# ln_g and ln_b applied to a tile's transposed rows, and W1 of a tile's expert fetched by DMA within SBUF

## The chip, the core and the metric

The kernel runs on one core of one Trainium2 chip. The metric is the device time of one execution in microseconds. Float32 data is used throughout; "fp32r" below is the form of float32 that TensorE multiplies in one pass.

## The reference, cut to what matters

```python
# x: 4096 tokens of 128; adj: 4096 x 4096, some 0.2% of it ones
x = x + relu(softmax(where(adj > 0, leaky(left[:, None] + right[None, :]), -inf)) @ layernorm(x))
# then a mixture of 8 experts, each token goes to its 2 best
xt = layernorm(x)
logits = xt @ Wr + br                     # top 2 experts and their weights
xn = layernorm(xt)
xe = xn * ln_g[e] + ln_b[e]
h = gelu(xe @ W1[e] + b1[e])              # 128 -> 512
y = h @ W2[e] + b2[e]                     # 512 -> 128
x = x + sum over the two experts of weight * y
```

## The kernel before

**Graph stage.** The 4096 rows of `adj` are taken in 8 groups of 512. Each group is read in 8 pieces of 1 MB into a ring of four (`adj_ring`); ScalarE turns a piece into bytes (line 597), TensorE transposes it (line 1285), VectorE makes a block of weights out of mask, row and column terms (line 1107, 32 blocks `b` a group), and TensorE adds up four 128x129 products per block (line 1301). The work on the sums of the group before (normalise, route, compute slots, send rows to `routed_rows` in DRAM) is hung between the blocks by tables of block numbers, on each engine its own.

In groups 3 to 6 TensorE also does `fold` (line 1339) behind blocks 21 and 22, for two experts per group: four products of W1 with that expert's `ln_b`, one column each, which VectorE adds to `b1` (`fold_b1`). ScalarE then multiplies that expert's W1 by `ln_g` (`scale_w1`, line 678), writes its high part `w1_high` in fp32r (`high_w1`, line 684), and GpSimd leaves the low part in `wide` (`low_w1`, line 544). So both halves of W1 lie in SBUF with `ln_g` folded in.

**Expert stage.** The routed rows are worked in 39 tiles of 256 rows that belong to one expert each. Which expert and which rows a tile has stands in `table`, computed on VectorE: the first 16 entries inside the last group, the others during steps 8 to 12. For tile q the steps are:

- SP loads the tile's rows (`rows_in`, line 392, ring of four `tile_rows`), once VectorE has copied destinations and gates out of tile q-4 (`info`).
- TensorE turns them (`rows_T`, line 1348), into the one PSUM buffer `psX`.
- ScalarE writes their high part `tile_T_high` (`turn_out`, line 741), VectorE the low part (`low_part`, line 1162).
- VectorE copies the two 128x512 parts of W1 of the tile's expert into `w_of_tile` (`fetch_w1`, lines 1156 and 1157), two slots.
- TensorE does `up` (line 1362, 12 matmuls), ScalarE `gelu` (line 749, four pieces), TensorE `down` (line 1403), VectorE adds b2 (`out_y`, line 1178), ScalarE multiplies by the gate (`gate`, line 756), GpSimd sends the rows out (`send`, line 581).

The order on each engine is written by hand. In step q, TensorE does `rows_T(q+2)`, `up(q+1)`, `down(q)`. ScalarE does `gelu(q)`, `turn_out(q+2)`, `gate(q-1)`. VectorE does `info(q)`, `out_y(q-1)`, `fetch_w1(q+2)`, `low_part(q+2)`. What is left of the last group's routing is put ahead of certain steps on each engine (`between`): on VectorE moments at steps 1 and 3, logits to chosen experts at 5, tokens at 6, slots at 7, the tile table at 8 to 12; on ScalarE the copy of the transposed rows at step 4 (`post_T`) and an exponential at step 6 (`post_exp`, which changes the function table and back); on TensorE the router product at step 4 (line 1316). SP writes eight blocks of padding rows to DRAM ahead of the rows of tiles 12, 13 and 14 (`pads`, line 376). The steps 0 to 15 are written out, the others run in loops of eight.

## Time and profile before

| | |
|---|---|
| median of 3 runs | 465.8 us (465.7 to 467.87) |
| the profiled execution | 466.1 us |
| its span | 463.9 us |
| mean granted TensorE clock | 0.967 |
| TensorE busy (matmul) | 427.1 us, 92% |
| VectorE / ScalarE / GpSimd busy | 340.8 / 303.9 / 240.6 us |

The graph stage ends at about 305 us from the span's start, the last `down` at about 444 us. The profile is read from TensorE, which is busy nearly throughout: first the chain of work that ended last, then TensorE's own row of instructions in time with the waits in brackets, then the engines on which it waits.

### The profile page before, as it was taken

How to read it: one execution, taken by the hardware profiler on the slowest of the kernel's cores; microseconds unless marked ns; L12 is line 12 of the kernel's file. 1: busy time of each engine (PE TensorE's matmuls, PEld its weight loads, DVE VectorE, ACT ScalarE, POOL GpSimd, SP SyncE). 2: the span in 40 equal slices, each digit the busy share in tenths (PEclk: the TensorE clock that was granted, in tenths of full speed). 3: DMA queues.
4: the chain of work that ended last, by engine and by line, in shares of the span. 5: the costliest groups of instructions: out<-in, count | busy, mean ns of one | idle time of the engine just before them, and what ended most of it. 6: DMA issues, size and time to landing. Idle time of an engine off the chain costs nothing.

```text
span 463.9 us, 11645 instructions
## 1 busy us (share of the span) xinstructions
PE 427.1 (92%) x3736; PEld 423.3 (91%) x3737; DVE 340.8 (73%) x1048; ACT 303.9 (66%) x585; POOL 240.6 (52%) x435
## 2 busy tenths in 40 slices
PE   2689999999999999999999999999998999999940
PEld 1679999999999999999999999999998999999940
DVE  0999889799787687688788799788775545545562
ACT  1269984964775965794984973347975777777730
POOL 4136213164266064464464464468378887676670
PEclk9769999999999999999999999999998999999995
DMA  7999999999897899788887860213154333223746
GB/s 240 401 386 355 341 379 256 370 347 356 273 311 245 273 331 350 265 235 292 272 246 278 272 211 19 47 45 84 50 143 124 92 88 90 77 75 86 249 156 232
DMA packets 62966, 103.69 MB, mean 224 GB/s; under 512 B 6464, under 2 KB 20448, under 8 KB 62912
## 3 DMA queue, kind: packets, MB, share of 16 engines
q1 hardware_dynamic: 57344, 92.94, 61.7%
q0 software_dynamic: 4848, 9.94, 6.4%
q8 instruction: 29, 0.48, 0.4%
q10 hardware_dynamic: 720, 0.13, 0.2%
q14 instruction: 25, 0.20, 0.1%
HBM read 89.51 MB, written 13.48 MB: 222 GB/s over the span
## 4 chain that ended last, share of the span: by engine, by line
PE 82%; DVE 5%; DMA 4%; issue 2%; ACT 2%; SPq 2%; POOL 2%; ACTq 0%; DVEq 0%; POOLq 0%
PE psum L1301 48%; PE psum L1403 13%; PE psum L1362 10%; PE psum L1285 6%; DVE products L828 2%; PE psum L1348 2%; DMA w_left_right<-in_L_gnn_w_left 2%; PE psum L1316 1%; PE psum L1339 1%; DMA adj_ring<-results 1%; POOL results L581 1%; SPq L376 1%; PE psum L1310 1%; DMA tile_rows<-routed_rows 1%; ACT x_norm_aug L672 1%
## 5 line engine op out<-in xcount | busy, mean ns | idle before, releaser
L1301 PE MATMUL psum<-x_norm_aug,p_buf 128*128 128x129 f32 x2048 | 247.1, 277 | 0.3 <-DVE p_buf L1107 0.3
L1301 PEld LDWEIGHTS psum<-x_norm_aug,p_buf 128*128 128x128 f32 x2048 | 237.4, 193 | 0.7 <-DVE p_buf L1107 0.6
L1107 DVE SCALAR_TENSOR_TENSOR p_buf<-beta_row,right_weight,psum 128x512 f32<-128x512 f32 x256 | 186.2, 743 | 26.3 <-PE psum L1301 20.6
L597 ACT ACTIVATE mask_ring<-adj_ring 128x1024 uint8<-128x1024 f32 x126 | 123.8, 1044 | 2.7 <-DMA adj_ring<-in_adj 2.7
L581 POOL DMA_INDIRECT results<-y_out,tile_dest x78 | 78.6, 1007 | 20.1 <-issue 17.2
L1403 PE MATMUL psum<-wide,hidden_T 128*128 x624 | 77.6, 278 | 1.0 <-ACT hidden_T L749 0.9
L1403 PEld LDWEIGHTS psum<-wide,hidden_T 128*128 128x128 f32 x624 | 74.3, 195 | 1.6 <-issue 1.6
L503 POOL DMA_INDIRECT routed_rows<-payload,slot x64 | 63.6, 994 | 19.0 <-issue 18.6
L749 ACT ACTIVATE hidden_T<-psum,ln_and_b_columns 128x256 f32<-128x256 f32 x156 | 61.3, 477 | 16.0 <-PE psum L1362 15.6
L1362 PE MATMUL psum<-tile_T_high,w_of_tile 128*128 128x256 f32 x312 | 64.9, 291 | 0.0
L1362 PEld LDWEIGHTS psum<-tile_T_high,w_of_tile 128*128 128x128 f32 x312 | 50.6, 188 | 0.0
L492 POOL TENSOR_TENSOR held_pool<-held_pool 128x1 f32<-128x1 f32 x47 | 12.7, 269 | 70.3 <-DVE slot L928 56.1
L1178 DVE TENSOR_TENSOR y_biased<-psum,b_row 128x256 f32<-128x256 f32 x39 | 16.5, 423 | 40.5 <-PE psum L1403 37.2
L647 ACT ACTIVATE y<-x_rows,post_mean_scratch 128x128 f32<-128x128 f32 x28 | 11.6, 483 | 49.9 <-POOL post_mean_scratch L472 49.9
L1362 PE MATMUL psum<-tile_T_low,w_of_tile 128*128 128x256 f32 x156 | 43.7, 280 | 0.0
L1285 PE MATMUL psum<-ident,mask_ring 128*128 128x128 f32 x256 | 39.5, 278 | 2.2 <-ACT mask_ring L597 2.0
L1285 PEld LDWEIGHTS psum<-ident,mask_ring 128*128 128x128 f32 x256 | 30.6, 144 | 3.1 <-ACT mask_ring L597 2.6
L756 ACT ACTIVATE y_out<-y_biased,tile_gate 128x128 f32<-128x128 f32 x78 | 27.1, 395 | 8.2 <-DVE y_biased L1178 8.0
L1362 PEld LDWEIGHTS psum<-tile_T_low,w_of_tile 128*128 128x128 f32 x156 | 29.6, 190 | 0.0
L1156 DVE CAST w_of_tile<-w_high 128x512 fp32r x39 | 17.2, 440 | 15.0 <-issue 13.4
L457 POOL TENSOR_TENSOR post_mean_scratch<-post_stats 128x4 f32<-128x4 f32 x14 | 2.8, 201 | 48.2 <-DVE hold L884 31.2
L741 ACT ACTIVATE tile_T_high<-psum 128x256 fp32r<-128x256 f32 x39 | 15.1, 387 | 18.4 <-PE psum L1348 18.3
(206 smaller groups left out, 420.5 us busy)
## 6 DMA issues: line engine op xcount, KB each, us to landing
adj_ring<-in_adj SPq DMA_DIRECT2D x64, 1024.0 KB, 9.4
tile_rows<-routed_rows SPq DMA_DIRECT2D x39, 130.0 KB
wide<-in_L_gnn_context SPq DMA_DIRECT2D x8, 512.0 KB, 9.0
x_rows<-in_x SPq DMA_DIRECT2D x4, 512.0 KB, 12.5
wide<-in_L_ffn_W SPq DMA_DIRECT2D x1, 2048.0 KB, 15.1
x_norm_aug<-results SPq DMA_DIRECT2D x4, 512.0 KB, 6.0
left_row<-left_rows SPq DMA_DIRECT2D x7, 256.0 KB, 8.8
results<-y_out,tile_dest POOLq DMA_INDIRECT x78
```

What stands on the lines that cost most here:

```text
L503: pool.indirect_dma_start(out=routed_rows, out_offset=bass.IndirectOffsetOnAxis(ap=slot[:, i, k:k + 1], axis=0), in_=pay[:, i, k], in_offs ...
L581: pool.indirect_dma_start(out=results, out_offset=bass.IndirectOffsetOnAxis(ap=dq[:, q, a:a + 1], axis=0), in_=yo[:, q, a], in_offset=None ...
L597: last = nc.scalar.activation(mring[:, n % RING, at], ring[:, n % RING, at], ACT.Sign)
L749: last = nc.scalar.activation(hT[:, q % 2, j], ps[:, psH + 2 * ((q + 1) % 2) + j // 2, (j % 2) * TR:(j % 2 + 1) * TR], ACT.Gelu, bias=b1c[ ...
L756: last = nc.scalar.activation(yo[:, q, a], yb[:, q % 2, a], ACT.Copy, scale=gq[:, q, a:a + 1])
L1107: nc.vector.scalar_tensor_tensor(pbuf[:, b % DEEP], beta_row[:, g % 2], wv[:, b:b + 1], turned_mask(b), ALU.max, ALU.mult).then_inc(masked, 1)
L1156: nc.vector.tensor_copy(w1e[:, q % 2, 0], w1_hi[:, bass.ds(e * H, H)])
L1178: nc.vector.tensor_tensor(yb[:, q % 2], ps[:, psY[q % 2], 0:2 * D].rearrange("p (a d) -> p a d", a=2), b2_row[:, bass.ds(e * D, D)].unsque ...
L1285: last = nc.tensor.transpose(ps[:, TURN + n % RING, i * P:(i + 1) * P], mring[:, n % RING, i].bitcast(FP32), ident[:])
L1301: last = nc.tensor.matmul(at, pbuf[:, b % DEEP, i * P:(i + 1) * P], xh[:, b], start=(b == 0 and i % 2 == 0), stop=(b == NB - 1), skip_grou ...
L1362: last = nc.tensor.matmul(at, w1e[:, q % 2, part, j * P:(j + 1) * P], rows[:, q % 2], start=(n == 0), stop=(n == 2))
L1403: last = nc.tensor.matmul(ps[:, psY[q % 2], a * D:(a + 1) * D], hT[:, q % 2, j, a * P:(a + 1) * P], w2[:, bass.ds(e * H + j * D, D)], star ...
```

## The change

`ln_g` and `ln_b` are no longer folded into W1 and b1. `fold`, `fold_b1` and `scale_w1` are gone. Instead VectorE, where it had copied W1 (`scale_rows` takes the place of `fetch_w1`), multiplies the transposed rows of the tile by `ln_g` and adds `ln_b` of its expert, from PSUM into a new buffer `tile_T_scaled` of two slots. `turn_out` and `low_part` read that buffer. The next `rows_T` waits for `scale_rows` instead of `low_part`.

The two parts of W1 of a tile's expert go from `w1_high` and `wide` to `w_of_tile` by two DMAs of 128x512 on SP's queue (`w1_in`), behind the rows of the same tile, now in a ring of four slots outside the adjacency ring. Ahead of all of these SP waits until all eight low parts are written (`w1_split`). `fetch_w1(0, 0)` in block 29 of the last group is gone; `scale_rows(0, 0)` stands behind the group.

```diff
...
+            def w1_in(h, q):
+
+                if not (isinstance(h, int) and UNROLL * h + q < WS):
+                    sp.wait_ge(h_ps, UNROLL * h + (q + 1 - WS))
+                e = sp.value_load(table[0:1, 0, bass.ds(UNROLL * h + q, 1)], min_val=0, max_val=E - 1)
+                for part in range(2):
+                    sp.dma_start(w1e[:, q % WS, part], w1_parts[part][:, bass.ds(e * H, H)]).then_inc(w1_ld[q % WS], 16)
+
+            def tile_in(h, q):
+                rows_in(h, q)
+                w1_in(h, q)
+
+            sp.wait_ge(w1_split, E)
+            steps(sp, tile_in, {12: (lambda: pads(0, 3),), 13: (lambda: pads(3, 6),), 14: (lambda: pads(6, E),),
...
-                act.wait_ge(x_turned, UNROLL * h + (q + 1))
-                nc.scalar.activation(xT_hi[:, q % 2], ps[:, psX, 0:TR], ACT.Copy).then_inc(xT_sb, 1)
+                act.wait_ge(x_scaled, UNROLL * h + (q + 1))
+                nc.scalar.activation(xT_hi[:, q % 2], xe[:, q % 2], ACT.Copy).then_inc(xT_sb, 1)
...
-            def fetch_w1(h, q):
+            def scale_rows(h, q):
 
                 e = dve.value_load(table[0:1, 0, bass.ds(UNROLL * h + q, 1)], min_val=0, max_val=E - 1)
+                dve.wait_ge(x_turned, UNROLL * h + (q + 1))
                 if not (isinstance(h, int) and UNROLL * h + q < 2):
-                    dve.wait_ge(h_ps, UNROLL * h + (q - 1))
-                nc.vector.tensor_copy(w1e[:, q % 2, 0], w1_hi[:, bass.ds(e * H, H)])
-                nc.vector.tensor_copy(w1e[:, q % 2, 1], w1[:, bass.ds(e * H, H)]).then_inc(w1_there, 1)
-
+                    dve.wait_ge(xT_sb, UNROLL * h + (q - 1))
+                    dve.wait_ge(x_low, UNROLL * h + (q - 1))
+                nc.vector.tensor_scalar(xe[:, q % 2], ps[:, psX, 0:TR], gcol[:, bass.ds(e, 1)], bcol[:, bass.ds(e, 1)],
+                                        ALU.mult, ALU.add).then_inc(x_scaled, 1)
...
+            wait_tested(dve, G * C - 1)
+            dve.wait_ge(table_ok, 1)
+            scale_rows(0, 0)
             low_part(0, 0)
-            fetch_w1(0, 1)
+            scale_rows(0, 1)
...
-            def fold(e):
-
...
-                    pe.wait_ge(x_low, UNROLL * h + q)
+                    pe.wait_ge(x_scaled, UNROLL * h + q)
...
-                pe.wait_ge(w1_there, UNROLL * h + (q + 1))
+                pe.wait_ge(w1_ld[q % WS], 2 * 16 * ((UNROLL // WS) * h + (q // WS + 1)))
...
-                    if b in (21, 22) and 0 <= g - W1_GROUP < E // 2:
-                        fold(2 * (g - W1_GROUP) + b - 21)
...
```

On TensorE, in group 3 behind block 21, the row of the program was this:

```order
L1301 MATMUL psum<-x_norm_aug,p_buf 128x129 x8
L1339 MATMUL psum<-ln_and_b_columns,wide 128x1 x4
L1301 MATMUL psum<-x_norm_aug,p_buf 128x129 x4
L1339 MATMUL psum<-ln_and_b_columns,wide 128x1 x4
L1301 MATMUL psum<-x_norm_aug,p_buf 128x129 x4
```

and is now the sums alone (line 1301 of before is line 1298):

```order
L1298 MATMUL psum<-x_norm_aug,p_buf 128x129 x4
L1282 MATMUL psum<-ident,mask_ring 128x128 x4
L1298 MATMUL psum<-x_norm_aug,p_buf 128x129 x16
```

The two pieces of fold are gone from between the sums, and nothing else moved there.

On VectorE, the end of step 2 before (line 1174 loads the expert's number for `out_y`, 1153 for `fetch_w1`; `wide` holds the low part of W1):

```order
L1174 TENSOR_LOAD tile_table_int
L1174 ISA x2
L1178 ISA [waits y_ps]
L1178 TENSOR_TENSOR y_biased<-psum,b_row 128x256
L1153 TENSOR_LOAD tile_table_int
L1153 ISA x2
L1156 ISA [waits h_ps]
L1156 COPY w_of_tile<-w_high 128x512
L1157 REGISTER_ALU
L1157 COPY w_of_tile<-wide 128x512
L1162 TENSOR_TENSOR tile_T_low<-psum,tile_T_high 128x256 [waits xT_sb]
```

and now:

```order
L1175 TENSOR_LOAD tile_table_int
L1175 ISA x2
L1179 ISA [waits y_ps]
L1179 TENSOR_TENSOR y_biased<-psum,b_row 128x256
L1152 TENSOR_LOAD tile_table_int
L1152 ISA x2
L1157 ISA [waits x_low,xT_sb,x_turned]
L1157 TENSOR_SCALAR tile_T_scaled<-psum,ln_and_b_columns 128x256
L1163 TENSOR_TENSOR tile_T_low<-tile_T_scaled,tile_T_high 128x256 [waits xT_sb,x_scaled]
```

One instruction stands where two copies stood, and the high part that ScalarE makes (`xT_sb`) now lies between two neighbouring instructions of VectorE.

On SP, from the third block of padding to the first of the next three, before:

```order
L376 DMA routed_rows<-padding 128x2x130
L391 TENSOR_LOAD tile_table_int [waits row_info]
L391 ISA x2
L392 ISA
L392 DMA tile_rows<-routed_rows 128x2x130
L375 TENSOR_LOAD pad_rows [waits pads_known]
```

and now:

```order
L379 DMA routed_rows<-padding 128x2x130
L394 TENSOR_LOAD tile_table_int [waits row_info]
L394 ISA x2
L395 ISA
L395 DMA tile_rows<-routed_rows 128x2x130
L401 TENSOR_LOAD tile_table_int [waits h_ps]
L401 ISA x2
L403 ISA
L403 DMA w_of_tile<-w_high 128x512
L403 REGISTER_ALU
L403 DMA w_of_tile<-wide 128x512
L378 TENSOR_LOAD pad_rows [waits pads_known]
```

Six more rows stand between a tile's rows and whatever SP does next.

## Rows read from the trace of the kernel before

**Rows 1.** The page: busy time, and TensorE's clock in 40 slices of the span.
```profile
PE 427.1 (92%) x3736; PEld 423.3 (91%) x3737; DVE 340.8 (73%) x1048; ACT 303.9 (66%) x585; POOL 240.6 (52%) x435
...
PEclk9769999999999999999999999999998999999995
```

**Rows 2.** Chain of work that ended last, groups 2 to 4: start, us, what.
```profile
112.54 0.89 PE psum L1301 x8
...
146.18 0.89 PE psum L1301 x8
...
153.31 0.79 PE psum L1339 x8
...
181.59 0.89 PE psum L1301 x8
```

**Rows 3.** Stretches: us, busy time of each engine, TensorE's clock, DMA share, GB/s.
```profile
78.00:112.00 34.00, 34.00 (x308) 33.81 (x307) 30.46 (x88) 22.73 (x36) 15.05 (x32) 1.00 1.01 359
...
357.00:437.00 80.00, 80.00 (x705) 80.00 (x705) 39.29 (x141) 61.19 (x165) 59.12 (x80) 1.00 0.34 95
```

**Rows 4.** TensorE in time, around the expert stage's waits: start, us, what [idle before].
```profile
303.38 2.14 PE L1301 MATMUL psum<-x_norm_aug,p_buf 128*128 128x129 f32 x16 [0.35 <-DVE p_buf L1107]
...
321.60 0.96 PE L1316 MATMUL psum<-w_router,yT 128*128 128x8 f32 x8
...
331.89 2.05 PE L1403 MATMUL psum<-wide,hidden_T 128*128 x16 [0.65 <-ACT hidden_T L749]
...
349.99 0.44 PE L1348 MATMUL psum<-ident,tile_rows 128*128 128x128 f32 x2 [1.83 <-DMA tile_rows<-routed_rows]
...
351.93 3.30 PE L1403 MATMUL psum<-wide,hidden_T 128*128 x16
355.07 0.38 PE L1348 MATMUL psum<-ident,tile_rows 128*128 128x128 f32 x2
...
356.71 1.95 PE L1403 MATMUL psum<-wide,hidden_T 128*128 x16
358.49 0.38 PE L1348 MATMUL psum<-ident,tile_rows 128*128 128x128 f32 x2
```

**Rows 5.** VectorE in time, steps 3 and 5, then a quiet step.
```profile
319.50 0.42 DVE L1178 TENSOR_TENSOR y_biased<-psum,b_row 128x256 f32<-128x256 f32 x1 [0.52 <-issue]
320.27 0.43 DVE L1156 CAST w_of_tile<-w_high 128x512 fp32r x1 [0.34 <-PE psum L1362]
...
326.94 0.43 DVE L1156 CAST w_of_tile<-w_high 128x512 fp32r x1 [0.34 <-issue]
...
356.15 0.43 DVE L1156 CAST w_of_tile<-w_high 128x512 fp32r x1 [0.34 <-issue]
```

**Rows 6.** ScalarE in time, steps 3 to 6, then a quiet step.
```profile
319.96 0.69 ACT L756 ACTIVATE y_out<-y_biased,tile_gate 128x128 f32<-128x128 f32 x2 [0.91 <-DVE y_biased L1178]
320.56 0.58 ACT L653 ACTIVATE yT<-psum 128x512 f32<-128x512 f32 x1
...
326.35 0.39 ACT L741 ACTIVATE tile_T_high<-psum 128x256 fp32r<-128x256 f32 x1 [0.33 <-PE psum L1348]
...
330.16 1.57 ACT L749 ACTIVATE hidden_T<-psum,ln_and_b_columns 128x256 f32<-128x256 f32 x4
...
357.08 1.57 ACT L749 ACTIVATE hidden_T<-psum,ln_and_b_columns 128x256 f32<-128x256 f32 x4 [0.54 <-PE psum L1362]
```

**Rows 7.** SP's DMA issues in time, the first four tiles, then tiles 12 and 13.
```profile
290.70 3.92 SPq L392 DMA_DIRECT2D tile_rows<-routed_rows  x4
...
341.73 0.40 SPq L392 DMA_DIRECT2D tile_rows<-routed_rows  x1
...
346.73 0.40 SPq L392 DMA_DIRECT2D tile_rows<-routed_rows  x1
```

**Rows 8.** DMA issues of the page: KB each, us from issue to landing.
```profile
out<-x_norm_aug SPq DMA_DIRECT2D x2, 512.0 KB, 4.8
```

**Rows 9.** GpSimd in time, the last low parts of W1.
```profile
293.03 2.51 POOL L544 TENSOR_TENSOR wide<-wide,w_high 128x512 f32<-128x512 f32 x2
```

More of the change, by code:

```diff
@@ L1098, in group @@
                         early_table[b]()
-                    if b == 28 and 0 <= g - W1_GROUP < E // 2:
-                        fold_b1(2 * (g - W1_GROUP))
                     if b % JB == 0:
@@ L1361, in up @@
                     for n, (part, rows) in enumerate(((0, xT_hi), (0, xT_lo), (1, xT_hi))):
-                        last = nc.tensor.matmul(at, w1e[:, q % 2, part, j * P:(j + 1) * P], rows[:, q % 2],
+                        last = nc.tensor.matmul(at, w1e[:, q % WS, part, j * P:(j + 1) * P].bitcast(FP32R), rows[:, q % 2],
                                                 start=(n == 0), stop=(n == 2))
```

52 lines of the change are left out of this document (15 added, 37 removed).

## The prediction

> **What bounds the kernel now.** I read the busy times first: TensorE is busy for 92% of the span, every other engine for 73% or less, and the clock row stands at 9 nearly throughout [rows 1]. TensorE sets the end, so a change pays where it takes work off TensorE and costs where it makes TensorE wait. The chain shows the graph stage as an unbroken row of sums [rows 2]. In the expert stage a quiet step is 3.42 us, from 355.07 to 358.49, and TensorE is busy for all 80.00 us of the stretch from 357 to 437 [rows 3, 4]. Its waits in brackets are few: 0.35 us on VectorE in the last group, 0.65 us on ScalarE at `down(6)`, 1.83 us on the rows of tile 13 [rows 4]. What bounds each stage is therefore TensorE's own work, but in steps 0 to 13 the other engines are near it. So I cost the change in three places.
>
> **1. The fold leaves TensorE.** From a point in group 2 to the same point in group 3 there are 146.18 - 112.54 = 33.64 us; from there to group 4, with two pieces of fold between, 181.59 - 146.18 = 35.41 us [rows 2]. The difference is 1.77 us per group. Two pieces of 0.79 us make 1.58 of it; the rest is that the sums start more slowly behind them. Over four groups (3 to 6) this is 4 x 1.77 = 7.1 us, and no less than the pieces alone, 8 x 0.79 = 6.3 us. Is something else late next? The stretch from 78 to 112 has no fold and even more traffic than groups 3 to 6 need, 359 GB/s at a DMA share of 1.01, and TensorE is busy for all 34.00 us [rows 3]; the other engines are at 30.46, 22.73 and 15.05 us there. `scale_w1` and `fold_b1` go from engines that TensorE does not wait for: nothing. I take -7.1 us.
>
> **2. The turn from groups to tiles.** VectorE no longer copies W1 in block 29, so the wait of 0.35 us there goes [rows 4]: -0.35 us. `scale_rows(0, 0)` costs some 0.4 us behind the last block, then ScalarE and the low part take 0.4 us each; that is done while TensorE still sums for 2.14 us. SP now waits for the last low parts, which end at 293.03 + 2.51 = 295.5 us, instead of starting at 290.7 [rows 7, 9]. Four rows issues took 3.92 us, the last of them 0.40, so one is (3.92 - 0.40) / 3 = 1.18 us of SP [rows 7]. A pair of W1 issues needs the same and one more DMA instruction, 1.18 + 0.40 = 1.6 us, which is an estimate from these rows. Rows and W1 of tile 0 are issued by 298.3, those of tile 1 by 301.1; TensorE wants them at 305 and 307. Hidden, with over 3 us to spare.
>
> **3. The tiles.** The price of one `scale_rows` is taken as 0.42 us, what VectorE needed for another 128x256 operation from PSUM (line 1178) [rows 5]; the bounds are nothing more than one of the copies it replaces, 0.43, and half of that. It stands where the first copy stood. In a quiet step the copy starts at 356.15, so the scaled rows are there at 356.6. ScalarE then writes the high part (0.39), gates (0.69) and begins `gelu` at about 357.75 instead of 357.08. It ends 1.57 us later, 359.3 [rows 5, 6]. `down` begins 1.78 us before the next `rows_T`, so the one that needs it is at 356.71 + 3.42 = 360.1 [rows 4]. Margin 0.8 us: quiet steps cost nothing.
>
> The margin is gone where the last group's routing is woven in. At step 3 VectorE comes to the copy only at 320.27 [rows 5]; the scaled rows are there at 320.7, the high part at 321.1, the gate at 321.7, and the copy of the transposed rows (0.58 us, 320.56 before) ends at 322.3. The router product wants it at 321.60 [rows 4, 6]: TensorE waits **0.7 us**. VectorE's work on the logits moves by as much, so its scaling at step 5 starts at 326.94 + 0.7 and ends at 328.1. Before, `turn_out` started at 326.35 and `gelu(6)` 3.81 us behind it, with the gate, two table loads and the exponential between [rows 5, 6]. Now `gelu(6)` starts at 328.15 + 3.81 = 331.95, which is 1.8 us later, and so is `down(6)`, since it waited for it already [rows 4]. TensorE has lost **1.8 us** by then, and everything behind, the number of padding rows too, comes 1.8 us later. The wait at `down(6)` is then 0.65 + 1.1 = about 1.8 us.
>
> SP wrote three blocks of padding between the rows of tiles 12 and 13, and TensorE waited 1.83 us for the latter [rows 4, 7]. The pair of W1 issues of tile 12 now stands in that gap. The rows of tile 13 go out at 346.73 + 1.8 + 1.6 = 350.1 and land 349.99 - 346.73 = 3.26 us later, at 353.4. TensorE goes on 3.4 us later than before: **another 1.6 us**. Behind it SP is some 1.6 us later per tile only until 14; TensorE takes the time from 349.99 to 355.07 over that step (half clock, below), so the rows of tile 14 come just in time. In the loop SP needs 1.18 + 1.6 = 2.8 us of 3.42 per tile and catches up.
>
> The Trainium skill weighs against this term ("DMA: Bandwidth & Descriptors", Issuing engines are not separate DMA queues): the sequencer's time to initiate a DMA "is usually small relative to the DMA itself". By it the W1 pair would add next to nothing to the rows of tile 13 and the sum would be 1.6 us less. The trace does not agree: in the rows above an issue of SP takes 1.18 us and a landing 3.26 us.
>
> Two more terms. The rows of tiles 12 to 14 now share the DMA engines with W1 and the last scatters; I put **0.5 us** (0 to 1.5). And the clock: after the idle time of 1.83 us `down` took 3.30 us where another takes 1.95, and that step 5.08 us where a quiet one takes 3.42, so such a fall costs 1.6 us [rows 4]. After 0.65 us idle there was none. The wait at `down(6)` becomes as long as the one that was followed by a fall. Whether it falls there is open; I put half, **0.8 us** (0 to 1.6).
>
> Sum against the profiled execution: 466.1 - 7.1 - 0.35 + 1.8 + 1.6 + 0.5 + 0.8 = 463.4. The profiled execution lies 0.3 above the median, so 463.1; I say **463.2 us**.
>
> **Rivals.**
> *The clock falls once more and the landings are slow.* Loss in the tiles 1.8 + 1.6 + 1.6 + 1.5 = 6.5, against 7.45 won: 464.9. For it speaks the wait of the same length at `down(6)`; against it that a gap there is one of several before which all was busy.
> *The chain of waits is looser than I read it.* If the engines' queues hide the pair of W1 issues and most of the delay at steps 3 to 6, the loss is 1 us or less: 466.1 - 7.45 + 1 - 0.3 = 459.4 to 460. Against it: SP's issues stand 1.18 us apart with nothing to wait for.
> *The transfers within SBUF become the bound (the slower side).* In the loop the DMA share is 0.34 [rows 3], so 0.66 x 3.42 = 2.26 us of all engines are free per step. The pair of parts has 512 KB. By the stretch from 78 to 112, 512 KB at 359 GB/s take 1.46 us: they fit. By the store of 512 KB out of SBUF, 4.8 us from issue to landing [rows 8], of which an issue and a latency may be 2 us, they take 2.8 us: then a step grows by some 0.5 us. Some 26 quiet steps make 14 us: 477. It decides as soon as the pair takes over 2.26 us. SP would be the bound in the same way if rows and W1 took it over 3.42 us instead of 2.8.
> *The groups do not get shorter*, because W1, W2 and adjacency together then want DMA at over 0.95 of its share: 4.5 to 7 us of the gain is missing, 466 to 468. Against it the stretch at 1.01.
>
> **Chances.** My forecast (462.2 to 463.5 and its near neighbours) 0.40, the looser chain 0.09: faster by over 0.5%, 0.48 with rounding. The second clock fall or slow landings 0.28 and short groups without gain 0.06: within 0.5%, which is 463.5 to 468.1 and about what a measurement of this kernel can tell from no change. Slower by over 0.5%, DMA or SP as the bound: 0.18. The range that leaves out half of the looser chain and most of the slower side is 460.2 to 468.5.
>
> **What would show it.** The chain should have groups 3 to 6 at 33.6 us like group 2. TensorE should wait about 0.7 us on ScalarE's transposed rows (`yT`) ahead of the router product, some 1.8 us at `down(6)`, and 1.8 to 3.5 us on the rows of tile 13; a second dip in the clock row near 335 us of before speaks for the first rival. In the loop, TensorE without waits and a DMA share near 0.34 + 1.46 / 3.42 = 0.8 keep the slower rival out. Waits of line 1362 on a DMA of `w_of_tile` in every step would make me wrong by the slower side; a rows issue of SP for tile 13 that comes less than 2 us later than before would make the third place too dear.

## The result, and the profile after

| | before | after |
|---|---|---|
| median | 465.75 us (465.45 to 467.87, 4 runs) | 478.41 us (477.39 to 479.87, 4 runs) |
| span of the profiled execution | 463.9 us | 476.0 us |
| mean granted TensorE clock | 0.967 | 0.974 |

The changed kernel takes 1.0285 times as long, with a 95% interval of 1.0253 to 1.0316 (the two medians of the table give 1.027). The forecast was 463.2 us, so its sign was wrong, and the time lies outside its range.

The page of the changed kernel, busy times and TensorE's clock in 40 slices, against [rows 1]:

```profile
PE 431.2 (91%) x3672; PEld 424.1 (89%) x3673; DVE 332.3 (70%) x1005; ACT 296.2 (62%) x577; POOL 236.6 (50%) x435
...
PEclk9999999999999999999999999998998999999975
...
PE 51%; SPq 19%; issue 8%; DVE 7%; DMA 6%; ACT 4%; POOL 4%; DVEq 1%; ACTq 0%; POOLq 0%
```

Every engine is busy for less time than before except TensorE, which has 64 matmuls less and is busy 4.1 us longer: a matmul of `down` takes 284 ns in the mean where it took 278, one of `up` by the high part 297 where it took 291. The last line is the chain's share by engine: 19% of the span is SP's sequencer, issuing DMAs and loading what it needs for them. No busy column shows that.

The chain in time, groups 1 to 7 (start, us, what), against [rows 2]:

```profile
78.76 0.90 PE psum L1298 x8
...
112.78 0.89 PE psum L1298 x8
...
146.40 0.90 PE psum L1298 x8
...
179.33 7.13 DMA routed_rows<-payload,slot
...
282.16 0.89 PE psum L1298 x8
```

The fold is gone. From group 3 to group 7 there are four groups, (282.16 - 146.40) / 4 = 33.94 us each; from group 2 to group 3 it took 33.62. One new wait stands among them, and the row behind it shows it in TensorE's own timeline (what [idle before]). The other rows are TensorE in the expert stage, against [rows 4]:

```profile
198.62 1.58 PE L1298 MATMUL psum<-x_norm_aug,p_buf 128*128 128x129 f32 x12 [1.00 <-ACT graph_sums L651]
...
319.84 1.06 PE L1313 MATMUL psum<-w_router,yT 128*128 128x8 f32 x8 [1.83 <-ACT yT L669]
...
322.92 3.05 PE L1386 MATMUL psum<-wide,hidden_T 128*128 x16
...
333.28 2.05 PE L1386 MATMUL psum<-wide,hidden_T 128*128 x16 [2.08 <-ACT hidden_T L759]
...
352.94 0.44 PE L1333 MATMUL psum<-ident,tile_rows 128*128 128x128 f32 x2 [1.68 <-DMA tile_rows<-routed_rows]
...
359.15 0.54 PE L1333 MATMUL psum<-ident,tile_rows 128*128 128x128 f32 x2 [2.57 <-DMA tile_rows<-routed_rows]
...
405.10 2.05 PE L1386 MATMUL psum<-wide,hidden_T 128*128 x16 [0.45 <-ACT hidden_T L759]
...
455.17 3.55 PE L1386 MATMUL psum<-wide,hidden_T 128*128 x16 [2.27 <-ACT hidden_T L759]
```

The waits are where the prediction put them (router product, `down(6)`, the rows behind the padding), but the first is 1.83 us instead of 0.7, and the rows of two tiles are late, not of one. The row at 405.10 is of the loop, where nothing waited before, and the last row is `down(38)`. TensorE's granted clock is 0.50, which is its lower level of 1.2 GHz, from 321.8 to 325.2, behind the wait of 1.83 us, and again from 359.4 to 362.7, behind that of 2.57 us. Before, there was one such stretch among the tiles, from 351.4 to 354.7.

The same two stretches as in [rows 3] (us, busy time of each engine, clock, DMA share, GB/s):

```profile
78.00:112.00 34.00, 34.00 (x308) 33.81 (x308) 30.45 (x89) 22.70 (x36) 14.92 (x32) 1.00 1.01 356
357.00:437.00 80.00, 76.94 (x644) 75.76 (x644) 33.51 (x110) 54.38 (x151) 51.16 (x72) 0.98 0.69 223
```

The DMA share doubled from 0.34 to 0.69 and leaves 0.31 free, yet TensorE is no longer busy throughout. Most of the missing 3.06 us is the end of the wait for the rows of tile 14, which lies inside this stretch (357.00 to 359.15).

VectorE in time, first step 3, then a step of the loop, against [rows 5]:

```profile
316.50 0.42 DVE L1179 TENSOR_TENSOR y_biased<-psum,b_row 128x256 f32<-128x256 f32 x1 [0.76 <-issue]
317.66 0.54 DVE L1157 TENSOR_SCALAR tile_T_scaled<-psum,ln_and_b_columns 128x256 f32<-128x256 f32 x1 [0.73 <-issue]
318.82 0.42 DVE L1163 TENSOR_TENSOR tile_T_low<-tile_T_scaled,tile_T_high 128x256 fp32r<-128x256 f32 x1 [0.62 <-ACT tile_T_high L751]
...
365.59 0.55 DVE L1157 TENSOR_SCALAR tile_T_scaled<-psum,ln_and_b_columns 128x256 f32<-128x256 f32 x1 [0.67 <-issue]
366.75 0.42 DVE L1163 TENSOR_TENSOR tile_T_low<-tile_T_scaled,tile_T_high 128x256 fp32r<-128x256 f32 x1 [0.62 <-ACT tile_T_high L751]
```

From `y_biased` to the low part are 318.82 - 316.50 = 2.32 us. In the same step of before `y_biased` started at 319.50 and the first copy at 320.27 [rows 5], and the low part at 320.94, so 1.44 us. VectorE's row became 0.88 us longer in a step where the prediction saw it unchanged: 0.39 us ahead of the scaling, 0.49 us behind its start, where VectorE now idles 0.62 us for ScalarE's high part. Ahead of the scaling stands the load of the expert's number, which took 0.553 us in the median from 297 to 325, where the same load took 0.310 us before (303 to 325). ScalarE in that step, against [rows 6]:

```profile
318.31 0.42 ACT L751 ACTIVATE tile_T_high<-tile_T_scaled 128x256 fp32r<-128x256 f32 x1 [2.92 <-DVE tile_T_scaled L1157]
318.63 0.68 ACT L766 ACTIVATE y_out<-y_biased,tile_gate 128x128 f32<-128x128 f32 x2
319.21 0.57 ACT L669 ACTIVATE yT<-psum 128x512 f32<-128x512 f32 x1
```

SP's DMA issues, around tiles 12 and 13, then the last ones, against [rows 7]:

```profile
343.45 0.40 SPq L395 DMA_DIRECT2D tile_rows<-routed_rows  x1
344.58 0.51 SPq L403 DMA_DIRECT2D w_of_tile<-w_high  x1
345.21 0.52 SPq L403 DMA_DIRECT2D w_of_tile<-wide  x1
346.85 2.84 SPq L379 DMA_DIRECT2D routed_rows<-padding  x3
350.58 0.40 SPq L395 DMA_DIRECT2D tile_rows<-routed_rows  x1
...
356.70 0.40 SPq L395 DMA_DIRECT2D tile_rows<-routed_rows  x1
...
441.71 0.38 SPq L395 DMA_DIRECT2D tile_rows<-routed_rows  x1
442.95 0.50 SPq L403 DMA_DIRECT2D w_of_tile<-w_high  x1
443.56 0.53 SPq L403 DMA_DIRECT2D w_of_tile<-wide  x1
444.40 1.89 SPq L416 DMA_DIRECT2D x_norm_aug<-results  x4
```

SP needs 7.13 us from rows to rows where it needed 5.00 [rows 7], and 6.12 us for the next tile. The final reads of `results` begin at 444.40; before, the same issue stood at 430.60. VectorE, which adds these results up between its last tiles, now waits for them:

```profile
450.99 1.23 DVE L1216 TENSOR_TENSOR x_norm_aug<-x_norm_aug 128x1024 f32<-128x1024 f32 x1 [2.00 <-DMA x_norm_aug<-results]
```

Behind it come `out_y`, the gate on ScalarE and `gelu(38)`, for which TensorE waits the 2.27 us at 455.17. The last low part of W1 [rows 9] ends earlier now, at 291.2, and holds nobody up. The first stores of `out` [rows 8] take 5.0 us where they took 4.8.

One more view was not among the rows of before: the instructions by which an engine's sequencer fetches the tile's expert from `table` into a register, in the stretch from 357 to 437 (duration ns min/median/max). For `down` of the kernel before, and then of the changed one:

```profile
L1397 PEldq TENSOR_LOAD <-tile_table_int x24: 297/302/317, 358.1 to 436.6; - x24
```

```profile
L1380 PEldq TENSOR_LOAD <-tile_table_int x22: 298/414/751, 359.3 to 435.5; - x22
```

The other engines show the same: SP's load for the rows rose from 268 to 548 ns (median), ScalarE's from 280 to 551, VectorE's for `out_y` from 309 to 579. (In this stretch those ahead of the scaling and of the W1 issues mostly kept their 304 and 279.) Neither the code nor the table of these loads was changed.

**Where the time went.** The starts of `rows_T(0)`, (6), (12), (15) and (38) cut the span in six. All are from one profiled execution each, in us:

| kernel | to tile 0 | 0 to 6 | 6 to 12 | 12 to 15 | 15 to 38 | to the end |
|---|---|---|---|---|---|---|
| before | 302.65 | 19.77 | 22.10 | 13.97 | 78.58 | 26.8 |
| after | 296.93 | 23.82 | 26.23 | 17.20 | 81.94 | 29.9 |
| difference | -5.7 | +4.1 | +4.1 | +3.2 | +3.4 | +3.1 |

### The profile page after: what moved, and what is told of

Same layout as the page of the kernel before. It is cut to its first block, busy times and chain, and to the rows that moved or that the text cites. A ratio compares the mean times of both kernels' runs of the same rounds, so it can differ in the third digit from the quotient of the medians.

```text
span 476.0 us, 11790 instructions
## 1 busy us (share of the span) xinstructions
PE 431.2 (91%) x3672; PEld 424.1 (89%) x3673; DVE 332.3 (70%) x1005; ACT 296.2 (62%) x577; POOL 236.6 (50%) x435
## 4 chain that ended last, share of the span: by engine, by line
PE 51%; SPq 19%; issue 8%; DVE 7%; DMA 6%; ACT 4%; POOL 4%; DVEq 1%; ACTq 0%; POOLq 0%
PE psum L1298 42%; SPq L403 7%; PE psum L1282 5%; SPq L394 4%; SPq L401 3%; SPq L395 3%; DVE products L837 2%; DMA w_left_right<-in_L_gnn_w_left 2%; DMA routed_rows<-payload,slot 1%; DMA x_norm_aug<-results 1%; POOL results L597 1%; PE psum L1313 1%; DMA adj_ring<-results 1%; PE psum L1386 1%; SPq L378 1%
## 5 line engine op out<-in xcount | busy, mean ns | idle before, releaser
L1386 PE MATMUL psum<-wide,hidden_T 128*128 x624 | 80.3, 284 | 5.9 <-ACT hidden_T L759 5.8
L1386 PEld LDWEIGHTS psum<-wide,hidden_T 128*128 128x128 f32 x624 | 76.0, 198 | 8.2 <-issue 7.7
L1347 PE MATMUL psum<-tile_T_high,w_of_tile 128*128 128x256 f32 x312 | 66.8, 297 | 1.1 <-issue 1.1
L1347 PEld LDWEIGHTS psum<-tile_T_high,w_of_tile 128*128 128x128 f32 x312 | 51.9, 193 | 1.8 <-issue 1.6
L751 ACT ACTIVATE tile_T_high<-tile_T_scaled 128x256 fp32r<-128x256 f32 x39 | 16.3, 417 | 53.4 <-DVE tile_T_scaled L1157 49.2
L508 POOL TENSOR_TENSOR held_pool<-held_pool 128x1 f32<-128x1 f32 x47 | 9.6, 204 | 75.0 <-DVE slot L937 45.5
L1347 PE MATMUL psum<-tile_T_low,w_of_tile 128*128 128x256 f32 x156 | 44.7, 286 | 0.0
L1157 DVE TENSOR_SCALAR tile_T_scaled<-psum,ln_and_b_columns 128x256 f32<-128x256 f32 x39 | 21.2, 544 | 23.7 <-issue 21.7
L1163 DVE TENSOR_TENSOR tile_T_low<-tile_T_scaled,tile_T_high 128x256 fp32r<-128x256 f32 x39 | 16.6, 425 | 24.5 <-ACT tile_T_high L751 24.5
```

Of the source, the lines that this page charges most:

```text
L1157: nc.vector.tensor_scalar(xe[:, q % 2], ps[:, psX, 0:TR], gcol[:, bass.ds(e, 1)], bcol[:, bass.ds(e, 1)], ALU.mult, ALU.add).then_inc(x_sc ...
L1347: last = nc.tensor.matmul(at, w1e[:, q % WS, part, j * P:(j + 1) * P].bitcast(FP32R), rows[:, q % 2], start=(n == 0), stop=(n == 2))
L1386: last = nc.tensor.matmul(ps[:, psY[q % 2], a * D:(a + 1) * D], hT[:, q % 2, j, a * P:(a + 1) * P], w2[:, bass.ds(e * H + j * D, D)], star ...
```

## The experiments

There were two questions: which half of the change costs (W1 by DMA, or the scaling), and by what. For the DMA half the theories were: SP's issuing time per tile (S in the expectations), the bytes of W1 that fill the DMA engines (T), and the bytes that slow the engines' register loads (L). For the other half it was the added pass of a tile's rows through VectorE, ScalarE and VectorE (H), with the place of the scaling in VectorE's row. The results are given as ratios to the kernel before, measured beside it, with a 95% interval.

### One half at a time

`dma_only`: the fold stays, nothing is scaled in the tiles; only W1 comes by DMA, in the ring of four.

```diff
-                    fetch_w1(*shifted(h, q, 2))
...
+            def tile_in(h, q):
+                rows_in(h, q)
+                w1_in(h, q)
```

> The kernel before with only the second half of the change: fold, scale_w1 and fold_b1 stay, the rows are not scaled on VectorE; the two W1 parts come by two DMAs on SP's queue into a ring of four. Theory S (SP's queue: rows and W1 of a tile take it 3.43 us, as much as TensorE's step of 3.42, so it can not make up what the padding rows cost it): the loss of steps 12 to 38 and of the tail is there without the scaling, some 3 + 3.4 + 3 us, so 474 to 476. Theory H (the added pass VectorE, ScalarE, VectorE of each tile's rows is what TensorE waits for): under 469. Theory T (the bytes of W1 fill the DMA engines): as S.

Measured: 1.0249 (1.0211 to 1.0287), 475.88 us, as S and T had it.

`scale_only`: no fold, rows scaled, but VectorE still copies W1.

```diff
-            steps(sp, tile_in, {12: (lambda: pads(0, 3),), 13: (lambda: pads(3, 6),), 14: (lambda: pads(6, E),),
+            steps(sp, rows_in, {12: (lambda: pads(0, 3),), 13: (lambda: pads(3, 6),), 14: (lambda: pads(6, E),),
...
+                    fetch_w1(*shifted(h, q, 2))
```

> The changed kernel with only the first half of the change: no fold, rows scaled on VectorE, but W1 copied by VectorE between the scaling and the low part, no W1 DMA. Graph stage 5.7 us shorter than before in every theory. S and T: the loss in steps 12 to 38 and in the tail is gone, what stays is that of steps 3 to 9 (5 to 7 us): 465 to 468. H: the loss stays in all of the expert stage, VectorE being fuller than in either kernel: over 472. If VectorE's own row passes 3.42 us per step in the loop, a third case: up to 475 with no wait on a DMA.

Measured: 1.0222 (1.0168 to 1.0276), 474.27 us, well over the 465 to 468 of S and T. So each half alone costs nearly all that both cost together. They overlap: a TensorE that waits for VectorE doesn't wait for SP. The losses lie apart in the table of stretches, though. `dma_only` has 19.11 us from tile 0 to 6, where before had 19.77, and loses 2.6 us in 12 to 15, 3.0 in the loop and 2.4 behind it. `scale_only` loses 5.9 us from 0 to 6, 5.1 from 6 to 12, and only 2.2 in the loop.

### SP's issues, or the bytes

`one_dma`: both parts in one DMA of twice the size, so that SP issues two DMAs per tile, not three.

```diff
-                for part in range(2):
-                    sp.dma_start(w1e[:, q % WS, part], w1_parts[part][:, bass.ds(e * H, H)]).then_inc(w1_ld[q % WS], 16)
+                sp.dma_start(w1e[:, q % WS], w1_both[:, :, bass.ds(e * H, H)]).then_inc(w1_ld[q % WS], 16)
```

> The changed kernel with both W1 parts in neighbouring columns of one buffer, fetched by one DMA of 128x2x512 in place of two of 128x512: the same bytes and packets, one issue less per tile. S: SP needs 2.8 us per tile instead of 3.43, so the loss in the loop (3.4 us) and in the tail (3 us) goes and that at the padding rows shrinks: 470 to 472. T: no change, 478. H: no change, 478.

Measured: 1.0289 (1.0255 to 1.0322), 478.0 us. SP's waits in the loop (us in total, times, longest), then the load for `down` (ns):

```profile
SPq L394 <- DVE tile_gate L1170: 10.6, 13, 1.4
SPq L401 <- PE psum L1346: 1.2, 3, 0.5
```

```profile
L1379 PEldq TENSOR_LOAD <-tile_table_int x22: 299/778/932, 358.1 to 437.0; - x22
```

SP waited 10.6 us for others in the loop, so it had slack, and yet the loop took 85.94 us, more than with two DMAs. SP's issuing as the only cause falls, and with it the 470 to 472 that S expected. What grew instead are the loads: 0.78 us in the median.

`small_w1`: the same two DMAs, but 64 of 512 columns each (32 KB). The rest of each part is left out, so the output differs.

```diff
-                    sp.dma_start(w1e[:, q % WS, part], w1_parts[part][:, bass.ds(e * H, H)]).then_inc(w1_ld[q % WS], 16)
+                    sp.dma_start(w1e[:, q % WS, part, 0:64], w1_parts[part][:, bass.ds(e * H, 64)]).then_inc(w1_ld[q % WS], 16)
```

> The changed kernel with the same two issues per tile, but of 64 columns each instead of 512, an eighth of the bytes; the rest of the part of W1 is left out (zeros or old values are multiplied). S: SP's issues stay as many, so 476 to 478.5. T: the DMA share in the loop falls from 0.69 to about 0.4 and the time to 470 or less. H: no change.

Measured: 1.0138 (1.0102 to 1.0174), 470.66 us. The window and the load for `down` of `small_w1`:

```profile
357.00:437.00 80.00, 80.00 (x686) 79.92 (x686) 35.40 (x114) 56.26 (x160) 53.50 (x75) 0.98 0.40 102
```

```profile
L1381 PEldq TENSOR_LOAD <-tile_table_int x23: 298/307/463, 360.8 to 436.5; - x23
```

With an eighth of the bytes and all of the instructions TensorE is busy throughout again, the loads are back at 0.31 us, and half of the loss is gone. So neither S (476 and more) nor T (470 or less) holds alone. 1.0285 - 1.0138 = 0.0147, some 7 us, is the price of the bytes.

`dma_only_small` is the same cut in `dma_only`.

> dma_only (fold kept, no scaling) with 64 instead of 512 columns in each of the two issues per tile; the rest of the W1 parts is left out. L: the loads are back at 0.27 to 0.31 us and of the 11 us that dma_only lost at most 4 are left: 466 to 469. S: as many issues of SP, so 473 to 476 as dma_only. It also says what the added pass of the rows costs, by its distance to small_w1 plus the 5.7 us that the fold is worth.

Measured: 1.0085 (1.0055 to 1.0115), 469.56 us; 1.0249 - 1.0085 = 0.0164, the same price.

`before_plus_fetch`: the kernel before, with the two DMAs added into a buffer that nobody reads. VectorE still copies W1.

```diff
+        w1x = sb("w1_unused", [P, 4, 2, H])
...
+                for part in range(2):
+                    sp.dma_start(w1x[:, q % 4, part], w1_parts[part][:, bass.ds(e * H, H)]).then_inc(w1x_ld[q % 4], 16)
```

> The kernel before, whole (VectorE still copies W1), plus the two W1 DMAs per tile into a buffer that nobody reads and for which no engine but SP waits. Theory L (the bytes of W1 within SBUF slow every sequencer's loads of a table entry, 0.27 to 0.31 us before, 0.4 to 0.6 in the changed kernel, and these stand between the engines' instructions): loads on VectorE and ScalarE over 0.4 us in the median of some lines, and over 472. Theory S (only SP's own queue comes late with rows): rows late at tiles 12 to 15, loads unchanged, 468 to 472. If W1 had only been late for its reader: 465 to 467.

Measured: 1.0263 (1.0211 to 1.0315), 478.47 us. The load and the loop of this kernel:

```profile
L1410 PEldq TENSOR_LOAD <-tile_table_int x22: 356/580/721, 358.5 to 434.6; - x22
```

```profile
357.00:437.00 80.00, 77.06 (x657) 75.03 (x656) 37.50 (x132) 55.39 (x152) 54.90 (x75) 1.00 0.69 223
```

No computation waits for these transfers, SP's own wait for a free slot doesn't show in the trace, and they cost as much as the whole change. A late arrival of W1 is not the cause.

### Neither: the floor

`after_no_fetch` and `before_no_fetch` fetch W1 for the first four tiles only and leave the rest of the fetches out, the first in the changed kernel, the second in the kernel before (which so has no copies of W1 either). Later tiles multiply by the wrong expert's W1.

```diff
-                w1_in(h, q)
+                if isinstance(h, int) and UNROLL * h + q < WS:
+                    w1_in(h, q)
```

> The changed kernel without W1 fetches but for the first four tiles; TensorE multiplies by the parts that lie in the four slots, so most tiles get another expert's W1. No SP work and no bytes, the scaling and the chain VectorE, ScalarE, VectorE stay. H (the added pass costs TensorE in steps 1 to 12): the loss there stays at 5 to 8 us against the 5.7 of the fold, 465 to 468, with waits for ScalarE at the router product and down(6). If what small_w1 lost was SP's issues instead: 459 to 462.

> The kernel before without its W1 copies and without fetches but for the first four tiles, the same part of the computation left out as in after_no_fetch. The floor of TensorE's own work with the fold: 464 to 466, since the copies hid behind TensorE; under 463 if VectorE's copies did cost. Its distance to after_no_fetch is fold against scaling alone: H says after_no_fetch is slower or equal, otherwise it is 4 to 6 us faster.

Measured: 1.006 (1.0039 to 1.0081) and 0.9948 (0.9925 to 0.997). With them the change can be walked in single steps, each between two kernels that were measured: taking VectorE's copies out gives 0.9948; taking the fold out and the scaling in, 1.006 (+0.0112, 5.2 us); SP's issues with an eighth of the bytes, 1.0138 (+0.0078, 3.6 us); the bytes, 1.0285 (+0.0147, 6.8 us). The first step says what the change could save on VectorE: 0.5%, 2.4 us, so the copies did cost something. The second is dear in spite of the saved fold. In the stretches 0 to 6, 6 to 12 and 12 to 15 it costs 4.2, 3.0 and 2.8 us, 10.0 in all. The prices depend on the order of the steps. Walked with the fold kept to the last, SP's issues cost 1.0085 - 0.9948 = 0.0137, 6.4 us, the bytes 0.0164, 7.6 us, and the exchange of fold for scaling only 1.0285 - 1.0249 = 0.0036, 1.7 us.

### The place of the scaling, and of the padding

`after_reorder`: `out_y(q-1)` moves from ahead of `scale_rows(q+2)` to between it and `low_part(q+2)`, into VectorE's idle time of 0.62 us.

```diff
+                if exists(h, q + 2):
+                    scale_rows(*shifted(h, q, 2))
                 if exists(h, q - 1):
                     out_y(*shifted(h, q, -1))
                 if exists(h, q + 2):
-                    scale_rows(*shifted(h, q, 2))
                     low_part(*shifted(h, q, 2))
```

> The changed kernel with out_y between scale_rows and low_part on VectorE, so that VectorE adds b2 while ScalarE makes the high part, instead of standing for 0.62 us per tile, and ScalarE has its input 0.8 us sooner. Theory H (the added pass is what TensorE waits for in steps 1 to 9): the loss there shrinks by 2 to 5 us, 473 to 476. Theory L (bytes and loads alone): no change, 477 to 479.

> after_no_fetch with the same reordering, W1 again fetched for the first four tiles only. H: of the 6 us between after_no_fetch and before_no_fetch plus the 5.7 of the fold, a good part comes back: 463 to 466. If the added pass costs by ScalarE's order and not by VectorE's wait: 467 to 469, no change.

(`no_fetch_reorder` is the same edit on `after_no_fetch`.) Measured: 1.024 (1.0198 to 1.0282) and 0.9925 (0.9899 to 0.995). Without the fetch the order gives 1.006 - 0.9925 = 0.0135, 6.3 us, and the scaled kernel is level with the folded one (0.9948), or ahead of it: the two intervals overlap. With the fetch the gain can't be told from none: steps 0 to 15 of `after_reorder` are 4.2 us shorter, but 2.6 us come back in the loop and behind it. SP is hardly sooner done: its final reads start at 443.16 instead of 444.40.

`scale_only_reorder` has the new order and VectorE's copies, with the padding spread over four tiles.

> scale_only (no fold, VectorE copies W1) with out_y between scaling and W1 copies and the low part last, and the eight padding blocks two by two ahead of tiles 12 to 15. A version that could beat both: H says 464 to 470 against 474 of scale_only; under 463 it would beat the kernel before, which I give one chance in four.

Measured: 1.0217 (1.0192 to 1.0242), 474.85 us, no change against `scale_only` and outside the 464 to 470 of H. That VectorE, with the copies, has no idle time to fill fits this, but was not shown by itself.

`before_pads`: only the padding is spread, two blocks ahead of each of tiles 12 to 15.

```diff
-            steps(sp, rows_in, {12: (lambda: pads(0, 3),), 13: (lambda: pads(3, 6),), 14: (lambda: pads(6, E),),
+            steps(sp, rows_in, {12: (lambda: pads(0, 2),), 13: (lambda: pads(2, 4),), 14: (lambda: pads(4, 6),), 15: (lambda: pads(6, E),),
```

> The kernel before with only the padding blocks spread two by two ahead of tiles 12 to 15 instead of 3, 3 and 2 ahead of 12 to 14. Tests the price of a delay of SP's queue there: before_no_fetch had no wait of 1.83 us and no slow clock at tile 13 and was 2.5 us faster. If SP's place there is what costs: 462.5 to 464 on the scale of 465; if not, 465.

Measured: 0.9996 (0.9978 to 1.0014). In the profiled execution the stretch from 12 to 15 is 2.1 us shorter, but tile 0 starts 0.9 us later, and the times say: the same.

`small_reorder`: new order, 64 of 512 columns.

> small_w1 (64 of 512 columns per issue) with out_y between scale_rows and low_part. If the added pass and the bytes are separate costs: 464 to 466, that is small_w1 less the 6 us that the reordering gave without fetches. If the reordering helps only where SP has no W1 issues: 468 to 471.

Measured: 1.0007 (0.9979 to 1.0035) against 1.0138 for `small_w1`: the order gives its 1.3% again once the bytes are gone.

### By what the bytes cost

`fixed_expert`: all transfers stay, but the expert is a constant of the code on TensorE, ScalarE and VectorE, which so do no loads for it, nor the arithmetic on registers that turned it into addresses; their rows, columns and biases are those of expert q mod 8, and the output differs.

```diff
-                e = pe.value_load(table[0:1, 0, bass.ds(UNROLL * h + q, 1)], min_val=0, max_val=E - 1)
+                e = q % E
```

> The changed kernel with the expert of a tile fixed at build time (tile number modulo 8) on TensorE, ScalarE and VectorE, so these engines load no table entry; SP's queue, its loads and all W1 bytes stay. Most tiles get another expert's bias, scale and W2. Theory L (the loads of these engines are the way on which the bytes act): 470 to 474, as small_w1 or better. If the bytes act by SP's own loads and late landings: 475 to 478.5, with waits for rows in the loop.

Measured: 1.0121 (1.0044 to 1.0198), 471.83 us. The window and TensorE's longest waits in the loop:

```profile
357.00:437.00 80.00, 77.40 (x669) 76.37 (x668) 33.07 (x112) 54.28 (x155) 51.50 (x73) 1.00 0.70 226
```

```profile
365.07 0.41 PE L1333 MATMUL psum<-ident,tile_rows 128*128 128x128 f32 x2 [0.92 <-issue]
...
394.62 0.44 PE L1333 MATMUL psum<-ident,tile_rows 128*128 128x128 f32 x2 [1.36 <-DMA tile_rows<-routed_rows]
```

The traffic is that of the changed kernel, 226 GB/s, and some 1.6% of its 2.9% are gone; by the two intervals it is 0.5% at the least. From tile 0 to 6 it takes 20.25 us, where `after` takes 23.82 and `small_w1`, with loads of normal length, 22.94. So there the ordinary length of the loads and what hangs on them weigh 2.7 us, their slowing 0.9 us more. From 6 to 12 it still takes 2.0 us more than before. The loop is no shorter, 82.71 us. SP keeps its loads there, and TensorE waits for rows: SP, which waited 43.5 us in this stretch before, waits for nothing here. As the run saves the loads whole, it shows more than their slowing.

`from_dram`: the parts of W1 are stored to DRAM in the graph stage, and all tiles but the first four fetch theirs from there. Same sizes, same count, the right expert.

```diff
-                    sp.dma_start(w1e[:, q % WS, part], w1_parts[part][:, bass.ds(e * H, H)]).then_inc(w1_ld[q % WS], 16)
+                    first = isinstance(h, int) and UNROLL * h + q < WS
+                    sp.dma_start(w1e[:, q % WS, part], (w1_parts if first else w1_dram)[part][:, bass.ds(e * H, H)]).then_inc(w1_ld[q % WS], 16)
```

> The changed kernel with both W1 parts stored to DRAM in the graph stage, two experts at a time, and fetched from there for all tiles but the first four (these from SBUF as before). Same bytes per tile into SBUF, none read from SBUF. If reading SBUF is what slows the loads: loads back at 0.27 to 0.31 us and 470 to 474, less 0 to 2 for the stores in the graph stage. If it is the writing or the traffic as such: loads stay at 0.4 us and more, 477 to 482.

Measured: 1.0121 (1.0046 to 1.0196), 473.54 us. Window, load for `down`, W1 issues, and SP's wait in the loop:

```profile
357.00:437.00 80.00, 77.75 (x674) 77.31 (x675) 35.91 (x118) 54.62 (x154) 54.29 (x76) 1.00 0.83 241
```

```profile
L1394 PEldq TENSOR_LOAD <-tile_table_int x23: 297/308/542, 358.2 to 435.1; - x23
...
L413 SPq DMA_DIRECT2D w_of_tile<-w_parts x46: 332/333/1094, 361.0 to 434.2; - x46
```

```profile
SPq L403 <- DVE tile_gate L1185: 6.2, 13, 0.8
```

More traffic, a higher share, and the loads are at 308 ns. So what slows the loads is that W1 is read out of SBUF, not the number of bytes moved nor the writing into it. (A transfer out of SBUF to another place was not tried against the loads.) The issues are shorter as well, 0.333 us against 0.497 and 0.529 (see below), so SP gets slack, and the loop takes 79.12 us. The run is not faster still because of its early tiles, 26.31 us from 0 to 6: their rows stand on SP's queue beside the last stores, and TensorE waits 1.40 and 3.14 us for them.

### Two kernels that might have been best

`best_scaled`: W1 split a group earlier and stored in good time, all tiles fetch from DRAM, the new order on VectorE, padding spread. `best_folded`: the same W1 path and padding, but with the fold kept and nothing scaled.

```diff
-W1_GROUP = 3
+W1_GROUP = 2
...
-                    sp.dma_start(w1e[:, q % WS, part], w1_parts[part][:, bass.ds(e * H, H)]).then_inc(w1_ld[q % WS], 16)
+                    sp.dma_start(w1e[:, q % WS, part], w1_dram[part][:, bass.ds(e * H, H)]).then_inc(w1_ld[q % WS], 16)
```

> The changed kernel with out_y between scale_rows and low_part, padding two by two ahead of tiles 12 to 15, and W1's parts prepared a group earlier (groups 2 to 5), stored to DRAM by SP in groups 4 to 7 and fetched from there for every tile. If the three costs are separate: the 1.029 of the change less 1.6% (bytes out of SBUF) less 1.3% (reordering) is about 1.000, and with the waits at the rows of tiles 12 to 14 gone 0.993 to 1.000, 461.5 to 465. If the stores or the DMA share of over 0.8 in the loop cost as much: 1.003 to 1.012.

> The kernel before, fold and scale_w1 kept but a group earlier, no W1 copies on VectorE; W1's parts stored to DRAM and fetched from there by two DMAs per tile, padding two by two. Its floor is before_no_fetch, 0.995. Expected 0.996 to 1.002; more if rows come late in the loop or at tile 12.

Measured: 1.0062 (1.0047 to 1.0076), 467.65 us, and 1.0135 (1.0109 to 1.0161), 470.28 us. Both beat the changed kernel, neither beats the one before, and both are slower than the 0.993 to 1.000 and the 0.996 to 1.002 expected. The loops are at 79.8 and 79.9 us, near the floor of 78.9. Against `no_fetch_reorder`, the profiled execution of `best_scaled` starts tile 0 3.1 us later and needs 3.4 us more from tile 12 to 15, where W1 issues and padding share SP's queue. Its graph stage has the stores, but they are not shown to be the cause of the later start: the profiled execution of `after_no_fetch`, without stores, starts tile 0 at 300.46, as late, behind a single wait of 2.40 us.

A TensorE that reads the expert's W1 in place, with neither copy nor fetch, wasn't tried, nor were W1's DMAs on another engine's queue than SP's.

## Why the prediction was wrong

**Part 1, the fold off TensorE: right in mechanism, a quarter too large.** It said -7.1 us with a lower bound of 6.3. Tile 0 is 302.65 - 296.93 = 5.72 us earlier. Groups are at 33.94 us, not 33.64, which takes 4 x 0.3 = 1.2 us off, and 1.00 of it is the wait at 198.62. It stands behind the scattered rows, 7.13 us in the chain, and GpSimd and ScalarE behind those. "Is something else late next?" was answered from the stretch 78 to 112, where routing is done too, but where GpSimd waits for no scattered row. In group 4 of the kernel before it already did, behind TensorE's back:

```profile
187.19 0.20 POOL L457 TENSOR_TENSOR post_mean_scratch<-post_stats 128x4 f32<-128x4 f32 x1 [5.34 <-DMA routed_rows<-payload,slot]
```

**Part 2, the turn: nearly held.** The wait of 0.35 us went. SP had W1 of tile 1 issued by 298.2, 2.9 us ahead of the forecast, since the low parts were ready sooner; but TensorE is 5.7 us earlier too, which the times of 305 and 307 had left out, and waited 0.28, 0.16 and 0.22 us for the rows of the next three tiles, where 3 us of spare time were expected.

**Part 3, the tiles: here the sign was lost.** It had 1.8 + 1.6 + 0.5 + 0.8 = 4.7 us; it was 5.7 + 12.1 = 17.8 us. What the sum priced at nothing are the added pass in the steps without routing ahead of them, the slowing of the loads, and SP as a bound. By its steps:

- *"The price of one `scale_rows` is taken as 0.42 us."* It is 0.544. That alone is 0.12 us of the 0.88 that VectorE's row grew by. The larger piece was named as a fact of order, that ScalarE's high part now lies between two neighbours of VectorE, and then given no price. VectorE stands still for some 0.6 us in every step. The two copies had filled that time.
- *"TensorE waits 0.7 us"* at the router product: 1.83. VectorE's row is longer in the steps ahead of it too, by 0.3, 0.6 and 0.3 us in steps 0, 1 and 2, and in them its moments feed the very transposes that the router product needs. So `y_biased` of step 3 starts 2.10 us behind its `rows_T` (316.50 - 314.40) where it was 1.31 (319.50 - 318.19). The prediction moved one instruction of one step and held the steps ahead of it as they were; it also put the scaling where the copy had stood, 0.39 us too early. After that wait the clock fell: `down` took 3.05 us and the step 325.80 - 320.75 = 5.05. So a fall came, but one wait earlier than where it was looked for, and at the price that was taken for one (1.6 us). A second one came at tile 14.
- *"The wait at `down(6)` is then 0.65 + 1.1 = about 1.8 us."* It was 2.08. The wait is near, its place is not: counted from tile 0, `down(6)` starts 333.28 - 331.89 + 5.72 = 7.1 us later than before, where 1.8 was forecast. The size is luck: TensorE and ScalarE were both late by then. No fall of the clock followed; the two that came stand at other waits.
- *"In the loop SP needs 1.18 + 1.6 = 2.8 us of 3.42 per tile and catches up."* The next tile's rows come 3.43 us after this tile's (305.97 - 302.54, when SP waits for nobody). The two W1 issues take 0.50 and 0.53 us, not 0.40 each, and in the loop the load ahead of the rows 0.55, not 0.27.
- *"... so the rows of tile 14 come just in time."* TensorE waited 1.68 us for tile 13 and then 2.57 us for 14. SP took 6.12 us between their rows, against 3.47 before (350.20 - 346.73); with less than nothing to spare at 3.43 per tile it can't catch up. The prediction also let TensorE take the step between them at half clock. It did not: no fall followed the 1.68 us, so TensorE came 1.6 us sooner to the wait for tile 14, and the fall followed that one.
- *"... quiet steps cost nothing."* This is the step that failed as an idea. Its margin of 0.8 us at `gelu` was nearly enough: without the fetch the loop takes 79.37 us. But a register load stands ahead of each `gelu`, `out_y` and `down`, and with the fetch these took 1.4 to 2 times as long. The loop is 3.4 us longer, and its waits in brackets (0.45, 0.36 and 0.33 us) are all for `gelu`, none for rows. SP, at 3.43 to 3.5 us a tile against a step of 3.42, had meanwhile become a second bound: before, it waited 43.5 us of these 80, after, not at all. That shows at the end. The chain that ended last runs along SP from 338 on to the final reads at 444.40. Behind them stand the wait of 2.00 us on VectorE and that of 2.27 us at `down(38)`, which then runs at a granted clock of 0.50 (455.0 to 458.3); this covers the 3.1 us that the end grew by. In `small_w1`, where the reads queue behind W1 as well but start at 436.29, the end takes 27.1 us, against 26.8 before.

**The rival with the right time had the wrong reason.** "The transfers within SBUF become the bound" gave 477 us by a lack of free DMA time. The share stayed at 0.69, and no `up` waited for `w_of_tile` in the loop; with a share of 0.83 `from_dram` runs its loop in 79.12 us. Its last sentence, that SP would be the bound if rows and W1 took it over 3.42 us, is the part that came true, through the end of the kernel and not through the step.

**The rule that was weighed.** In `small_w1`, where the transfers are an eighth of the size, the stretch from 12 to 15 still takes 16.45 us against 13.51 without the fetch. Of these 2.9 us some 1.6 are a fall of the clock that the other run does not have (granted 0.57 from 357 to 361), so 1.3 us are left for the issues; in the loop the same kernel takes 79.09 against 79.37, so there the issues cost nothing. The Trainium skill ("DMA: Bandwidth & Descriptors", Issuing engines are not separate DMA queues) calls the time to initiate a DMA usually small relative to the DMA. By a single DMA the trace agrees: the issue of the rows of tile 14 takes 0.40 us, and they land 2.45 us behind its start (359.15 - 356.70). The 1.18 us that the prediction held against the rule were the distance of two issues, loads and waits included. By a tile the issues are not small: three of them with their loads take SP as long as the step. There the prediction did well to follow the trace, and took too little.

**What stays open.** Why reads out of SBUF by DMA slow the sequencers' loads was not shown, only that they do. How the 6.8 us of the bytes divide between loads on the engines and loads on SP isn't settled either: `one_dma`, in which SP had slack and TensorE waited only 2.3 us for rows, has a loop 7 us over the floor, and `fixed_expert`, in which only SP has loads, one 4 us over it. In the changed kernel the two overlap.

## What to carry to other kernels

Count what a sequencer does per step (loads of registers, issues, waits) like busy time, for the queue that only issues DMAs too, and compare it with the step: it shows in no busy column, but in the chain as "SPq". A chain VectorE, ScalarE, VectorE costs VectorE the whole time of ScalarE's part unless other work is put between; here moving one instruction was worth 1.3% where SP was not the bound. And a copy that runs beside the bound may be cheaper than a DMA that is free on paper: the copies cost 2.4 us in all, the transfers that replaced them 10 with the scaling and 14 with the fold.

## What the runs showed of the hardware

**DMAs that read SBUF slow the register loads that fall into them, on TensorE, VectorE, ScalarE and SP alike.** The median load for `down` in the loop is 0.302 us before, 0.414 after, 0.580 in `before_plus_fetch` and 0.778 with one DMA of both parts (at most 0.932). It is 0.307 with an eighth of the bytes and 0.308 where the same bytes come from DRAM at a higher share. The table that is loaded lies in SBUF too. Which loads are slow is a matter of time, not of the engine. In the changed kernel, from 357 to 437, 66 of the 73 loads that start 0.3 to 2.0 us behind the start of a W1 issue take over 0.4 us, and 5 of the 59 others; in `from_dram` 6 of 97 do. So ScalarE's median is 0.551 us in the changed kernel and 0.284 us, as before, in `dma_only`, where most of its loads start over 1.9 us behind a W1 issue.

**An issue costs more with a register in the address of an SBUF source.** The issues of W1 in the changed kernel (ns):

```profile
L403 SPq DMA_DIRECT2D w_of_tile<-w_high x23: 497/497/986, 357.8 to 436.2; - x23
...
L403 SPq DMA_DIRECT2D w_of_tile<-wide x23: 522/529/842, 358.5 to 436.8; - x23
```

From DRAM the same issue takes 333 ns, and the one DMA for both parts 631. A store out of the same `w_high` with no register in its address took 358 ns in `from_dram`.

**The clock and idle time.** In the changed kernel the granted clock fell to 0.50 behind idle times of TensorE of 1.83 us (at 319.84, `down` 3.05 us) and 2.57 us (at 359.15), but not behind 2.08 us (at 333.28, granted clock 1.00 from 333.0 to 336.0, `down` 2.05 us) nor behind 1.68 us (at 352.94). In the kernel before it fell behind 1.83 us and not behind 0.65 [rows 4]. The length of one wait does not decide it.
